# Update gate in the order batch 1, batch 0, and the kept slots split around the softmax scores, in a slot-attention kernel

**Trace summary.** How to read it: one execution, slowest core, us unless ns; L and a number is a source line. 1 busy time by engine, 2 the same in 40 slices (tenths; PEclk the granted TensorE clock), 3 DMA queues, 4 the chain that set the end, 5 groups by cost and what they waited for, 6 DMA issues and landing times.

```text
span 150.7 us, 2787 instructions
## 1 busy us (share of the span) xinstructions
PE 129.8 (86%) x1039; PEld 97.4 (65%) x1039; DVE 99.5 (66%) x315; ACT 82.4 (55%) x160; POOL 24.5 (16%) x45
## 2 busy tenths in 40 slices
PE   0798999899899898998978439799999999999960
PEld 0594666485475564754846337699988897989740
DVE  2974971597896997986988899456685330352461
ACT  1645683646837746667348289281982146243630
POOL 4641904000403104004000330006000000000000
PEclk9999999999999999999999755999999999999998
DMA  4999970000000000000000000000000000040004
GB/s 124 276 194 335 390 257 0 0 0 2 4 0 0 0 0 4 0 2 0 4 0 0 0 0 0 0 4 2 0 4 0 0 0 4 0 139 4 0 0 139
DMA packets 7852, 7.12 MB, mean 47 GB/s; under 512 B 408, under 2 KB 5792, under 8 KB 7840
## 3 DMA queue, kind: packets, MB, share of 16 engines
q1 hardware_dynamic: 7404, 6.76, 14.5%
q10 hardware_dynamic: 436, 0.20, 0.6%
HBM read 5.91 MB, written 1.05 MB: 46 GB/s over the span
## 4 chain that ended last, share of the span: by engine, by line
PE 76%; ACT 11%; DVE 7%; DMA 2%; issue 1%; ACTq 0%
PE ps L1257 10%; PE ps L1245 10%; PE ps L1081 9%; PE ps L1062 7%; PE ps L1055 7%; PE ps L1166 7%; PE ps L1271 5%; PE ps L1089 5%; ACT z_b L408 5%; PE ps L1038 2%; DMA x_tok<-in_x_dram 2%; PE ps L960 2%; PE ps L1011 2%; PE ps L1290 1%; PE ps L1021 1%; PE ps L948 1%
## 5 line engine op out<-in xcount | busy, mean ns | idle before, releaser
L1245 PE MATMUL ps<-h,W_t 128*128 128x128 f32 x128 | 15.9, 277 | 0.9 <-ACT h L444 0.8
L403 ACT ACTIVATE ps<-ps,half_b 128x512 f32<-128x512 f32 x12 | 7.9, 662 | 15.7 <-PE ps L1062 15.7
L1245 PEld LDWEIGHTS ps<-h,W_t 128*128 128x128 f32 x128 | 15.1, 192 | 2.1 <-issue 1.3
L1089 PE MATMUL ps<-attn,VW 32*128 32x256 f32 x144 | 12.9, 426 | 3.3 <-DVE ps L683 2.4
L883 DVE TENSOR_TENSOR y_lo<-ps,y_hi 128x256 fp32r<-128x256 f32 x8 | 3.4, 425 | 18.5 <-ACT y_hi L523 18.5
L1081 PE MATMUL ps<-h,whhT 128*128 128x256 f32 x48 | 13.5, 403 | 1.2 <-ACT z_b L408 1.2
L1062 PE MATMUL ps<-h,whhT 128*128 128x256 f32 x48 | 13.3, 398 | 0.0
L683 DVE SCALAR_TENSOR_TENSOR ps<-r_b,ps 128x512 f32<-128x512 f32 x12 | 7.8, 692 | 7.6 <-ACT r_b L396 7.6
L1089 PEld LDWEIGHTS ps<-attn,VW 32*128 32x128 f32 x144 | 5.7, 183 | 10.2 <-DVE ps L683 4.8
L1081 PEld LDWEIGHTS ps<-h,whhT 128*128 128x128 f32 x48 | 8.2, 189 | 5.9 <-ACT z_b L408 3.2
L1055 PE MATMUL ps<-h,whhT 128*128 128x256 f32 x48 | 11.6, 381 | 0.0
(11 more groups left out here) (161 smaller groups left out, 275.3 us busy)
## 6 DMA issues: line engine op xcount, KB each, us to landing
W_t<-in_L_ffn_W_dram SPq DMA_DIRECT2D x1, 2048.0 KB, 9.6
x_tok<-in_x_dram SPq DMA_DIRECT2D x4, 256.0 KB, 3.7
out_dram<-h SPq DMA_DIRECT2D x4, 256.0 KB, 2.3
n_b<-in_L_xattn_gru_whh_dram SPq DMA_DIRECT2D x1, 192.0 KB, 4.1
n_b<-in_L_xattn_gru_wih_dram SPq DMA_DIRECT2D x1, 192.0 KB, 3.1
n_b<-in_ctx_dram ACTq DMA_DIRECT2D x1, 64.0 KB, 3.0
Wq_t<-in_L_xattn_Wq_dram SPq DMA_DIRECT2D x1, 64.0 KB, 3.8
n_b<-in_L_xattn_Wk_dram ACTq DMA_DIRECT2D x1, 64.0 KB, 3.5
```

What stands on the lines that cost most here:

```text
L403: nc.scalar.activation(HV[i], HV[i], ACT.Identity, bias=half_b[:, 2:3]).then_inc(s["hb"], 1)
L1089: last = mm(to[:, hf, :], VW[b][p:p + M, gate * P:(gate + 1) * P], attn[g][p:p + M, :], start=False, stop=True, skip_group_check=True)
L1245: last = mm(hid_bank[e][:, j * BG * CAP:(j + 1) * BG * CAP], W1_t[:, ex_, j * P:(j + 1) * P], rhs, start=True, stop=True)
```

**Old kernel.**

- median of 3 runs (lowest, highest): 152.14 us (151.98, 152.35)
- profiled execution, its own time: 152.54 us
- its span in the profile: 150.7 us
- PE busy: 129.8 us, 86% of the span
- DVE busy: 99.5 us, 66%
- ACT busy: 82.4 us, 55%
- POOL busy: 24.5 us, 16%

**Task.**

```
Pn = rmsnorm(ctx, input_norm_w);  k = Pn @ Wk.T;  v = Pn @ Wv.T
slots = layernorm(x)
for _ in range(3):
    q = rmsnorm(slots, slot_norm_w) @ Wq.T
    attn = softmax(q @ k.T * SCALE, over the slots)      # 512 slots, 32 context vectors
    attn = attn / (sum(attn, over the context) + 1e-6)
    u = attn @ v
    r = sigmoid(u @ Wir.T + slots @ Whr.T + biases)      # reset gate
    z = sigmoid(u @ Wiz.T + slots @ Whz.T + biases)      # update gate
    n = tanh(u @ Win.T + bin + r * (slots @ Whn.T + bhn))
    slots = (1 - z) * n + z * slots
x = x + slots
x = x + switch_ffn(layernorm(x))                         # top-1 router, 8 experts, capacity 64
```

**Modification.** PE forms attention's part of the update gate for batch 1 first, and ACT takes its tanh first. The thresholds of everything that waits for `tz` follow. `slots_z(og, 1)`, which needs batch 1's banks, waits for one `update` instead of two. `scaled_scores` and, in the last half, `x2_back(0)` and `x2_back(1)`, which need batch 0's banks, wait for two instead of one. DVE's `kept_slots` of batch 1 moves ahead of `scaled_scores`, and that of batch 0 stays behind `maxima`. In the last half both stay where they were, in the order 1, 0.

```
 # ACT, in update(g, i, t)
-                s, b, k = S[g], batch(g, i), BG * t + i + 1
+                s, b, k = S[g], batch(g, i), BG * t + BG - i
 # ACT, in the loop over the halves and in the last half
+                update(g, 1, t)
                 update(g, 0, t)
-                update(g, 1, t)
 # DVE, in scaled_scores(g, t)
                 if g == 1:
-                    dve.wait_ge(S[0]["tz"], BG * t + 1)
+                    dve.wait_ge(S[0]["tz"], BG * (t + 1))
                 elif t > 0:
-                    dve.wait_ge(S[1]["tz"], BG * (t - 1) + 1)
+                    dve.wait_ge(S[1]["tz"], BG * t)
 # DVE, in kept_slots(g, i, t) and weigh_n(g, i, t)
-                dve.wait_ge(s["tz"], k)
+                dve.wait_ge(s["tz"], BG * t + BG - i)
 # DVE, in new_slots(g, i, t)
-                dve.wait_ge(s["zh"], k)
+                dve.wait_ge(s["zh"], BG * t + BG - i)
 # DVE, in the loop over the halves
                 spread_rho(og, ot)
+                kept_slots(g, 1, t)
                 scaled_scores(og, ot)
                 maxima(og, ot)
                 kept_slots(g, 0, t)
-                kept_slots(g, 1, t)
 # DVE, in the last half
+            kept_slots(g, 1, t)
             kept_slots(g, 0, t)
-            kept_slots(g, 1, t)
 # PE, in slots_z(g, i, t), for i == 1
                 elif g == 1:
-                    pe.wait_ge(S[0]["tz"], BG * (t + 1))
+                    pe.wait_ge(S[0]["tz"], BG * t + 1)
                 elif t > 0:
-                    pe.wait_ge(S[1]["tz"], BG * t)
+                    pe.wait_ge(S[1]["tz"], BG * (t - 1) + 1)
 # PE, in attn_z(g, t)
-                for i in range(BG):
+                for i in reversed(range(BG)):
 # PE, in x2_back(b), for b < 2
-                    pe.wait_ge(S[1]["tz"], BG * (ITERS - 1) + 1)
+                    pe.wait_ge(S[1]["tz"], BG * ITERS)
```

**Estimate beforehand.** PE's stream was taken to set the pace (76% of the span). Five halves at 0.24 us gave -1.2, the tail +0.1, so -1.1 us from the 152.14 median: 151.04 us, range 149.7 to 151.9.

**After the run.** Faster: a run takes 1.1% less time than it did.

| | before | changed |
|---|---|---|
| median (lowest, highest) of 6 runs each | 152.12 us (151.76, 152.71) | 150.77 us (150.24, 151.14) |
| ratio, 95% interval | | 0.9894 [0.9861, 0.9927] |
| profiled execution, its span | 152.54, 150.7 us | 151.05, 149.2 us |

The change made the kernel 1.35 us faster by the medians; 151.0 was forecast, in a range from 149.7 to 151.9. Beside its own variants the changed kernel was timed again: 151.02 us, ratio 0.9926 [0.9903, 0.9949].

The account below looks back on a forecast made before the run.

Parts of the forecast that it names:

- PE's wait: `slots_z(og, 1)` at L1081, needing one `update`, starts at 60.67 instead of 60.99, bringing `slots_r` 0.23 to 0.24 us forward per half.
- 0.16 in hand: Margin at `slots_r(og, 0)`: the first `candidate` is ready at 61.57, 0.16 us before the forecast start at 61.73.
- DVE's order: `scaled_scores` starts 0.59 us later, `kept_slots` of batch 1 fills the gap, and DVE loses between nothing and 0.01.
- Whether it lasts: To the half's end: L659 moves with PE's `denominators`, so 0.24 us is kept, 1.2 over five halves (0.75 to 1.4).
- The bound of 0.28: DVE's path at L659: DVE is free only when `new_slots` is through at 65.29, so the gain would stop at 0.28 us.
- The tail: Last half: `x2_back(0)` waits for both updates, 0.31 us later; `choose` comes 0.05 to 0.16 later, taken as 0.10.
- the 0.08 that PE was to make up: Last half: if PE recovers 0.08 us behind the `x2_back` wait, as at L1081, only 0.05 is left.
- Rival A: TensorE's clock returns earlier in the dispatch, gaining at most 2.4 us, middle 1.2: 149.8 us; chance 0.15.
- the sum's assumption: Around the dispatch, the clock's fall and return keep their distance to the work, so the 1.1 us shift is kept whole.
- B: Something else ends late each half, L659 or `slots_r(og, 0)`, leaving half the gain: 151.6 us; chance 0.12.
- C: No gain: the 0.24 us comes back as PE idle time before `attn_r`; 152.1 to 152.3 us; chance 0.08.
- D: Slower: the clock returns only behind the dispatch, costing 2.4 us (0.77 to 2.8): 153.4 us; chance 0.07.

**Why the prediction was right.**

The mechanism, the places and the direction held. By its steps:

1. PE's wait. Right, as putting the old threshold back shows, and 0.28 us a half instead of 0.24. The mis-sized term is the distance behind L1081. The prediction took 1.06 us for an unhindered one, from 57.86 to 58.92 in the earlier trace rows, and held the 0.97 before L1055 for a repair by the wait. Unhindered, L1081 to L1055 is 59.59 to 60.55 = 0.96. So the distance differs by what follows, `attn_z` or `slots_r`, and not by the wait. The earlier start of L1081, 0.31, was passed on whole to L1055. Behind that 0.03 is lost: from L1055 to L1029 it is 1.76 where it was 1.73. There the profile puts 0.8 us in 5 times of idle weight load down to L414, the `candidate`, the wait that was named as next:

```profile
60.48 1.59 PEld L1055 LDWEIGHTS ps<-h,whhT 128*128 128x128 f32 x8 [0.16 <-ACT n_b L414]
```

The load starts 0.05 behind the end of the first `candidate` (59.74 + 0.69 = 60.43), and 0.07 ahead of its matmul; in the kernel before it was 0.21 ahead (61.75 and 61.96). The prediction's 0.16 in hand was counted to the matmul and left out that its weights have to be loaded first. The distance is 1.75 to 1.77 in the profiles in which this load is late, and 1.72 or 1.73 in those with the old wait at L1081.

2. DVE's order. Right to 0.01 where L635 is concerned (59.99, which is 0.69 behind L690's start and not 0.60; 0.14 behind the second `update`). The 1.1 us behind L690 that stand among its signs are a slip: its own working gives 0.6 to 0.7. DVE did not lose but won 0.11 by L705. Of this 0.03 is there at L698, since L690 starts 0.04 behind the `update` where L635 had needed 0.15. The rest comes at `softmax_scale` (L654): in the kernel before it started at 64.00, 0.03 behind the end of PE's `exp_sums` (63.69 + 0.28), so it waited for PE, and now it starts at 62.81, 0.22 behind that end (62.31 + 0.28). That the split is needed was shown by the kernel without it. `exps` was 0.04 behind the maxima and no PE time hung on it.
3. Whether it lasts. It did. The bound of 0.28 that was named for DVE's path is also what was measured, but that is luck, since the bound was not in force. L659 starts 0.07 behind the end of PE's `denominators` (64.19 and 63.49 + 0.63 = 64.12), as it did before (65.57 and 65.50). DVE could have started it sooner: L659 comes 1.30 behind the start of `new_slots` here, and 1.19 (64.96 to 66.15) in the kernel without the split, where DVE is what is late. So the 0.28 is PE's own: 0.31 less the 0.03 of step 1.
4. The tail. 0.13 to 0.14 for 0.10, inside the ends of 0.05 and 0.16. The working's own 0.13, without the 0.08 that PE was to make up, was the true value: from L1115 to L1126 it is 0.93 with the wait and without.

Sum: 1.26 for 1.1, both errors in the one term, the distance behind a matmul that had waited. The rest of the measured 1.35 lies in the spread of the runs.

Rival A is half right, and not as a rule of this change. The clock's low stretch differs from profile to profile: the dispatch took 6.63 us before, 6.65 in the changed kernel and 6.78 in its second profile, 5.89, 5.81 and 5.98 in the three with a half of 10.29 to 10.50 us, and 5.32 and 5.25 in two with a half of 10.01. It isn't the shift of the work that moves it, since in four of these profiles the dispatch starts at the same place, 87.51 to 87.55, and takes 6.65, 6.78, 5.32 and 5.25. Windows of half a microsecond, first from the changed kernel, then from the one with `attn_n` split, show where the clock falls and returns (the third number from the end is the clock's share of full speed):

```profile
83.00:83.50 0.50, 0.00 (x0) 0.00 (x0) 0.45 (x2) 0.00 (x0) 0.44 (x1) 0.70 0.00 0
93.00:93.50 0.50, 0.50 (x2) 0.40 (x2) 0.48 (x1) 0.00 (x0) 0.00 (x0) 0.56 0.00 0
```

```profile
83.50:84.00 0.50, 0.00 (x0) 0.00 (x0) 0.45 (x3) 0.00 (x0) 0.50 (x1) 0.72 0.00 0
90.50:91.00 0.50, 0.50 (x3) 0.42 (x3) 0.50 (x2) 0.50 (x1) 0.00 (x0) 0.95 0.00 0
```

That is 1.2 GHz from 83.20 to 93.44 in the one and from 83.72 to 90.55 in the other. The low stretch is 10.24 us long in the kernel before and in both profiles of the changed one, and 6.83 in the other five with the pause. So the sum's assumption, that fall and return keep their distance to the work, held by luck in the pair that was measured. The rule of the Trainium skill that was cited, that the gate's watch doesn't restart with the kernel (TensorE: Matmul & The Clock Gate, Part 1), agrees with the four profiles. What that play costs or gives is up to 1.4 us in a single run, as much as the change. B and C fell with the half of 10.01 us, and D was seen in no profile.

**What to carry to other kernels.**

When two alike pieces of work run one behind the other and two engines each need one of them, take first the piece that the engine on the path needs, and give the other engine something to do in between that needs only the first piece: both together gave halves of 10.01 us, DVE's order alone 10.30, the kernel without the split 10.50. Read an instruction's cost at a place with the same successor, count the load of its weights when its slack is worked out, and look in the code behind a loop for consumers that the loop doesn't have (here 0.14 us). Where a pause lets TensorE's clock fall ahead of a long burst, fill it before small changes are compared, and leave it filled if that pays (here 1.37 us in the kernel before, timed side by side, as much as the change).

**What the runs showed of the hardware.**

- One of the two pairs of 32-row matmuls took no less time than both. With `attn_n`'s second pair alone it was 0.63 us to the next instruction, with both pairs 0.65, so splitting their wait gained 0.02 us at most.
- In eight profiles with the pause, the granted clock stayed at 1.2 GHz for 10.24 us in three and for 6.83 in five, and fell between 0.5 and 2.4 us behind the end of the last of PE's `logits`.
- Seven added matmuls (3.5 us of PE's time in the pause) kept the granted clock at 2.4 GHz and paid for themselves: they lie wholly beside DVE's and ACT's chain, and the dispatch began 11.41 us behind the sixth `attn_r` with them and 11.39 without.
- DVE's ordinary instructions started 0.03 or 0.04 us behind the end of the ACT instruction that released them: L690 behind L408 (59.26 to 59.30), and L683, which has two waits in the program, behind L396 (56.88 + 0.68 = 57.56 to 57.59). L635, the custom reduction, also with two waits, started 0.14 behind L408 where nothing else held it (61.31 to 61.45, in the kernel without the split). So two waits alone don't cost the 0.1; whether it is the kind of instruction or the order of its waits was not tried.
